# A decoder layer with routed experts: where ScalarE splits the last two expert matrices

## The diff under test

In ScalarE's loop over the steps of stage two, the high splits of matrices 0 to 13 stay where they are. Those of matrices 14 and 15 (steps 16 and 17) move from ahead of the normalisation to the end of the step. Their waits on `w_lo` keep their values, 14 and 15, and move along.

```diff
                 if j + 1 < NB2:
                     turn_in2(j + 1)
-                if 2 <= j < 2 + 2 * E3:
-                    if j - 2 == 2 * E3 - 2:
-                        act.wait_ge(w_lo, 2 * E3 - 2)
-                    if j - 2 == 2 * E3 - 1:
-                        act.wait_ge(w_lo, 2 * E3 - 1)
+                if 2 <= j < 2 * E3:
                     high_weights(j - 2)
                 if j >= 2:
 
@@
                     act.wait_ge(t3_done, j - 1)
                     wait(act, lg_done, j - 2)
                     act.activation(x3T[:, :, :].rearrange("p c q -> p (c q)"), ps_x3t[:, :], ACT.Copy).then_inc(x3T_done, 1)
+                if 2 * E3 <= j < 2 + 2 * E3:
+
+                    act.wait_ge(w_lo, j - 2)
+                    high_weights(j - 2)
```

## The computation

```python
x = x + attn(layernorm(x), Wi, Wf, Wg, g_norm_weight, Wo)
x = x + xattn(layernorm(x), token_ids, ctx, ctx, ctx)   # g = silu(x @ C_e.T); u = x @ C_e.T; (g * u) @ C_e
x = x + ffn(layernorm(x), ...)

# ffn
probs = softmax(x @ gate_w)
gate_score, gate_idx = top_k(probs, 2)
gate_score = gate_score / sum(gate_score)
combine = einsum('tk,tke->te', gate_score, onehot) * alpha
h = gelu(einsum('th,ehi->eti', x, fc1_w) + fc1_b)
y = einsum('eti,eih->eth', h, fc2_w) + fc2_b
out = einsum('eth,te->th', y, combine)
```

## Baseline

| | before |
|---|---|
| time, median of 3 runs | 691.12 us (689.75 to 691.74) |
| time of the profiled execution | 687.39 us |
| span of the profiled execution | 685.6 us |
| TensorE (PE) busy | 594.9 us, 87% |
| VectorE (DVE) busy | 441.9 us, 64% |
| ScalarE (ACT) busy | 299.4 us, 44% |
| GpSimd (POOL) busy | 221.0 us, 32% |
| mean granted clock of TensorE | 0.942 |
| the 16 high splits of ScalarE | 2.00 us each, the last two at 360.20 and 371.69 |

### Its profile

One profiled execution on the slowest core, in us unless ns is written; L12 is line 12 of the kernel. 1 busy time (PEld: TensorE's weight loads), 2 busy tenths in 40 slices (PEclk: granted clock), 3 DMA queues, 4 the chain that ended last, 5 costly groups with the idle time before them and its releaser, 6 DMA issues.

```text
span 685.6 us, 9931 instructions
## 1 busy us (share of the span) xinstructions
PE 594.9 (87%) x3084; PEld 383.4 (56%) x3084; DVE 441.9 (64%) x761; ACT 299.4 (44%) x424; POOL 221.0 (32%) x219
## 2 busy tenths in 40 slices
PE   2986998999899799999997703899999999999981
PEld 2864877787777556555654502455555555555540
DVE  6798488778789567776674497355555555555550
ACT  4635566656654267766765300233232233232320
POOL 2011111101203235555643314034444434443331
PEclk9999899899999999999999955999999999999996
DMA  8863544834303846777781531054444555444532
GB/s 300 320 241 123 198 176 175 312 148 163 119 31 113 311 168 236 280 264 280 268 292 65 193 143 44 19 92 90 81 84 86 93 94 88 82 82 89 93 62 31
DMA packets 46576, 105.03 MB, mean 153 GB/s; under 512 B 4864, under 2 KB 4864, under 8 KB 46272
## 3 DMA queue, kind: packets, MB, share of 16 engines
q0 software_dynamic: 14512, 40.38, 24.1%
q1 hardware_dynamic: 24624, 49.34, 20.2%
q10 hardware_dynamic: 7392, 14.68, 5.9%
HBM read 74.76 MB, written 29.62 MB: 152 GB/s over the span
## 4 chain that ended last, share of the span: by engine, by line
PE 61%; DVE 21%; ACT 6%; DMA 5%; issue 4%; POOL 1%; SPq 0%; DVEq 0%; ACTq 0%; POOLq 0%
PE bank L579 17%; PE bank L580 16%; PE bank L581 16%; PE bank L718 7%; DVE scan_state L1093 3%; DMA x_rows_dram<-x_norm,row_of_slot 2%; PE bank L737 2%; DVE scan_state L1096 2%; DVE scan_input L1087 2%; DVE scan_state L1100 2%; DVE scan_input L1084 2%; DVE mixed_T L1103 2%; ACT sigmoid_o L925 1%; DMA out_rows<-y_rows,row_of_slot 1%; DMA attn_raw<-in_wfT 1%
## 5 line engine op out<-in xcount | busy, mean ns | idle before, releaser
L557 POOL DMA_INDIRECT out_rows<-y_rows,row_of_slot x39 | 61.8, 1586 | 139.9 <-DVE y_rows L1649 115.2
L579 PE MATMUL bank<-x_norm_T,attn_w 128*128 128x512 f32 x192 | 76.7, 399 | 8.4 <-ACT g_squared L933 4.4
L580 PE MATMUL bank<-x_norm_T,attn_w 128*128 128x512 f32 x192 | 75.5, 393 | 0.0
L581 PE MATMUL bank<-x_norm_T,attn_w 128*128 128x512 f32 x192 | 75.3, 392 | 0.0
L1031 ACT ACTIVATE hidden<-hidden_pre 128x512 f32<-128x512 f32 x39 | 24.5, 629 | 112.0 <-DVE hidden_pre L1640 112.0
L579 PE MATMUL bank<-expert_w,x_T 128*128 x156 | 59.8, 383 | 2.2 <-DVE x_T L1634 2.1
L579 PE MATMUL bank<-expert_w,hidden_T 128*128 x156 | 59.1, 379 | 1.8 <-DVE hidden_T L1653 1.8
L580 PE MATMUL bank<-expert_w,x_T 128*128 x156 | 59.6, 382 | 0.0
L581 PE MATMUL bank<-expert_w,x_T 128*128 x156 | 59.6, 382 | 0.0
L580 PE MATMUL bank<-expert_w,hidden_T 128*128 x156 | 59.1, 379 | 0.0
L581 PE MATMUL bank<-expert_w,hidden_T 128*128 x156 | 59.1, 379 | 0.0
(11 more groups left out here) (267 smaller groups left out, 1380.7 us busy)
## 6 DMA issues: line engine op xcount, KB each, us to landing
to_measure<-in_expert_w ACTq DMA_DIRECT2D x14, 1024.0 KB, 5.4
raw<-in_expert_w SPq DMA_DIRECT2D x10, 1024.0 KB, 5.6
ctx_stage<-in_expert_w SPq DMA_DIRECT2D x6, 1024.0 KB, 5.4
attn_raw<-in_ctxT SPq DMA_DIRECT2D x4, 1024.0 KB, 13.2
x_residual<-in_x SPq DMA_DIRECT2D x16, 256.0 KB, 4.3
x_rows_dram<-x_residual SPq DMA_DIRECT2D x16, 256.0 KB, 4.4
fc_bias_rows<-in_fc_b SPq DMA_DIRECT2D x2, 2048.0 KB, 10.8
x_norm<-in_x SPq DMA_DIRECT2D x3, 1024.0 KB, 5.8
```

The lines of the kernel that those rows point to most:

```text
L557: pool.indirect_dma_start(out=out, out_offset=bass.IndirectOffsetOnAxis(ap=row3[:, j:j + 1], axis=0), in_=yb[:, j % 2, :], in_offset=None, ...
L579: pe.matmul(dst, lhs_lo, rhs[0], start=(n == 0), stop=False)
L580: pe.matmul(dst, lhs_hi, rhs[0], start=False, stop=False)
L581: return pe.matmul(dst, lhs_hi, rhs[1], start=False, stop=last)
```

## Measured

The kernel now needs 1.1% less time.

| | after |
|---|---|
| time, median of 4 runs | 681.62 us (679.4 to 686.63) |
| the kernel before, median of its 4 runs | 691.3 us (689.75 to 691.74) |
| ratio of the two | 0.9888, 95% interval 0.984 to 0.9936 |
| time and span of the profiled execution | 679.4 us, 677.7 us |
| TensorE, VectorE, ScalarE, GpSimd busy | 590.8, 441.7, 299.1, 218.8 us |

First the timeline of the kernel after, the lines that answer to the earlier trace rows: ScalarE from the SiLU of step 16 to that of step 18, and TensorE's turns of the normalised rows.

A forecast was written before the change was run, and what follows sets the result against it. The prediction took TensorE to set the pace where the change acts. From 691.1 us it took 6.25 us for the two disturbed steps and added 0.1 us for the splits, giving 685.0 us, between 683.4 and 687.2.

The forecast's parts named there:

- the low clock: Granted TensorE clock of 0.85 after the first gap, in the first disturbed step of stage two; its removal put at 1.7 us.
- The 1.99 us behind the copies: ScalarE's idle time in an ordinary stage-two step, from the end of the last copy to the next SiLU.
- the two gaps: TensorE idling for late normalised rows in the last two split steps, 2.23 us each, claimed to go.
- the split fits behind the last copy: First disturbed step: copy ends at 361.97, split runs until 363.97, next SiLU due at 363.96.
- the two risks: Low clock comes elsewhere: 686.7 us; late copies push each split into the next SiLU: 692.8 us (slower: 0.02).
- one sum: Excess of the two disturbed steps over an ordinary 7.53 us: 3.97 and 2.28 us, 6.25 us together.
- The split just fits the idle 1.99 us. I allow 0.1 us for the two together.: Cost of both 2.00 us splits behind the copies in the two disturbed steps, 0.1 us added to the time.
- What follows moves up with it: Logits, routing and third stage, released by TensorE's last block, start earlier with it; no needed transfer waits for a fixed time.

## Afterwards

### Why the prediction was right in kind and short in size

The main cause of the gain: ScalarE works in program order, and in two steps it had a wait of 2.16 us for VectorE and a split of 2.00 us ahead of the normalisation and copies that TensorE needs, with slack for only one of the two. TensorE then idled 2.2 us twice, and the low clock after the first gap cost another 1.7 us. With the splits at the end of the step the two steps went from 11.50 and 9.81 to 7.36 and 7.37 us, 6.58 us together. Counted from the SiLU at which the first of them starts, the second stage ended 6.87 us earlier. The medians over more runs, 689.58 and 682.15 us, differ by 7.4 us.

The slack that mattered is the one ahead of the copies. In the kernel after, with nothing put there, ScalarE is idle for 2.03 us until TensorE has turned the hidden rows:

```profile
366.19 0.60 ACT L1006 ACTIVATE hidden_T<-bank 128x512 f16<-128x512 f32 x1 [2.03 <-PE bank L718]
```

The split of 2.00 us fits into it, and the wait of 2.16 us nearly does: with the wait alone there TensorE idled 0.34 us. Both together, 4.16 us, exceed it by 2.13 us by this estimate, near the 2.23 us that TensorE idled. The 1.99 us behind the copies, of which the prediction speaks, are the same spare time in a step that has a split ahead of them.

- **The mechanism was right.** The prediction said that the two gaps vanish and that the split fits behind the last copy. In the trace the split ends at 361.80 and the next SiLU starts at 361.85, with TensorE busy for all of both steps; the low clock did not come elsewhere in them, and no split ran into the next SiLU, the two risks that the prediction had named. On in-order execution the Trainium skill (PSUM — Partial Sum Buffer, Engine vs sequencer instructions) says that ScalarE's queue is "strict FIFO"; the trace agrees: before the change the copy of the turned hidden rows stood behind the waiting split although its data had come, since the turn ended at 360.73 and the copy began at 362.81.

```profile
360.13 0.60 PE L718 MATMUL bank<-ident,hidden 128*128 128x128 f32 x4
...
362.81 0.57 ACT L1010 ACTIVATE hidden_T<-bank 128x512 f16<-128x512 f32 x1
```

- **Neither the wait nor the place alone was the cost.** The prediction took the whole loss from one sum and did not split it. With the waits left ahead of the normalisation and only the splits moved, the steps took 7.91 and 7.92 us, 0.55 above the change, and the kernel 684.86 us against its 682.15. In the steps in which ScalarE waits for nothing, the split ahead of the copies cost 0.17 us: with all sixteen splits moved such a step took 7.36 us instead of 7.53. Together, in the kernel before, they cost 4.14 and 2.44 us.
- **The low clock follows a gap, as predicted, but it is not tied to the gap of one step.** With each of the two gaps filled by nine useless matmuls and everything else left as before, the granted clock of the first step stayed at 1.00, where it was 0.85, and the step took 9.81 instead of 11.50 us: 1.69 us, for which the prediction had 1.7. By the granted clock, 1.00 is TensorE's 2.4 GHz, and the matmuls of the slow part of the kernel before ran at 1.2 GHz: they started 0.43 us apart instead of 0.22.

```profile
358.40 0.38 PE L580 MATMUL bank<-ctx_w,hidden_T 128*128 x1
358.62 0.38 PE L581 MATMUL bank<-ctx_w,hidden_T 128*128 x1
...
364.07 0.63 PE L581 MATMUL bank<-ctx_w,x_norm_T 128*128 x1
364.50 0.63 PE L579 MATMUL bank<-ctx_w,x_norm_T 128*128 x1
```

The Trainium skill (TensorE: Matmul & The Clock Gate, Part 1, What's actually happening) says that a clock gate passes all or only some of the clock pulses by how busy the engine has been; the filled gap agrees, and so do the two spacings. But tying it to the gap of the first step was too firm: with only the first split moved, the second gap, harmless before, was followed by the low clock, and that kernel saved 2.28 us up to the routing in the trace, not the 4.1 that follow if the low clock belongs to that gap alone.
- **The term that was mis-sized: "The split just fits the idle 1.99 us. I allow 0.1 us for the two together."** It took the ordinary step of 7.53 us as the floor and added a cost. But an ordinary step has a split of its own ahead of the copies, and TensorE's load of the normalised rows for their turn waits 0.19 us in it:

```profile
353.14 0.42 PEld L718 LDWEIGHTS bank<-ident,x_norm 128*128 128x128 f32 x4 [0.19 <-ACT x_norm L1005]
```

The steps with the split behind went to 7.36 us, below the ordinary ones: a gain of 0.17 us each instead of a cost of 0.05. Another 0.29 us came behind the two steps, where TensorE's last turn of normalised rows took 0.65 us instead of 0.94. This one is the clock's and no part of the change: the same turn took 0.65 or 0.66 us in four of the seven profiles and 0.94, 1.11 and 1.12 in the others. The prediction's saving of 6.25 - 0.1 = 6.15 us was 6.58 us in the two steps and 6.87 us up to the routing.
- **The range was too narrow.** Three runs of the kernel before, within 2 us of each other, were known when it was stated. Over 35 runs the kernel before ranged from 683.54 to 693.42 us, and stretches of code ahead of the change alone moved by 3.4 us between profiles. The median of the first four runs after, 681.62 us, lies below the range of 683.4 to 687.2; the measured ratio of 0.9888 with the predicted baseline of 691.12 gives 683.4, its lower edge, and the later 12 runs, at a ratio of 0.9901, give 684.3, 0.7 us from the 685.0 forecast. That it comes so near is in part luck, as the interval of that ratio is 5 us wide. Over all 16 runs of the kernel after and 50 of the kernel before the medians are 681.96 and 689.67 us, 7.7 us apart. So some 2 us of the 9.7 us between the first medians, 691.3 and 681.62, are scatter.
- **"What follows moves up with it"** held up to the routing (8.81 us ahead there). At the end of the span the lead was 7.9 us. From the first step of the routing to the end the kernel before took 291.0 us in its profile and the six other profiles 291.3 to 295.0, the same code in all, so this stretch scatters by more than what was lost in it.

### What to carry to other kernels

On an engine that works in order, compare wait plus work of an instruction with the slack of its step: here a wait of 2.16 us and a split of 2.00 us each nearly fitted a slack of 2.03 us, and together they cost 6.6 us in two steps. Work that nobody needs soon belongs behind what the limiting engine waits for, above all where it waits itself, since by the end of the step the wait may already be over. Before a difference of 1% is put down to a change, compare a stretch that the change cannot reach: in these traces it moved by up to 3.4 us.

### What was not expected of the hardware

- The low clock is not a fixed price of each gap. Gaps of 2.23, 2.23 and 2.22 us between turns on TensorE were followed by a granted clock of 0.85, 1.00 and 0.85 over their steps, the last one in the very step that had 1.00 in the kernel before. A gap of 2.18 or 2.19 us before the last turn of the second stage stands in all seven profiles. In four the turn behind it still ran in 0.65 or 0.66 us, as in the kernel after, in three it took 0.94 to 1.12, as in the kernel before. In the last 2.5 us ahead of the routing the granted clock was 0.50 in all seven.

```profile
390.74 0.94 PE L718 MATMUL bank<-ident,x_norm 128*128 128x128 f32 x4 [2.19 <-ACT x_norm L1005]
```

```profile
382.22 0.65 PE L718 MATMUL bank<-ident,x_norm 128*128 128x128 f32 x4 [2.18 <-ACT x_norm L1001]
```

- In some steps the limit is a store, wherever the split stands: ScalarE may not normalise a block until the scatter of the normalised rows two blocks earlier has landed. With the splits behind the copies it was held for 0.98, 1.86 and 2.47 us in three profiles; the first cost nothing, the last two made a step 7.62 and 8.22 us long, where 7.36 is the step without it. In the kernel before, the store held it for 0.65 us after the split in a step of 8.29 us, where 7.53 is ordinary. Such steps are part of why unchanged code takes different times: the fourteen steps ahead of the first disturbed one took 106.95 us in the kernel before, with two of them, and the same code 105.40 us in one profile of the kernel after, with none.

```profile
306.34 0.81 ACT L1005 ACTIVATE x_norm<-x_rows,minus_mean_rstd,rstd 128x512 f32<-128x512 f32 x1 [0.65 <-DMA x_rows_dram<-x_norm,row_of_slot]
```
